# A transformer layer kernel: VectorE's order around the norm's root, the weight joins and the residual wait, other banks for the second feed-forward chunk, one rotation moved

### Which function is being tuned?

```python
def _layernorm(x, axis=-1, eps=1e-05):
    m = jnp.mean(x, axis=axis, keepdims=True)
    v = jnp.var(x, axis=axis, keepdims=True)
    return (x - m) / jnp.sqrt(v + eps)

# x: (8, 512, 512) float32; 16 heads, D_NOPE, D_ROPE, D_V = 128, 64, 128
def attn(hidden_states, ...):
    q = _rmsnorm(hidden_states @ wq_a.T, q_norm_w)
    q = (q @ wq_b.T).reshape(b, s, NH, D_QK)
    kv = hidden_states @ wkv_a.T
    kv_c, k_pe = _rmsnorm(kv[..., :KV_LORA], kv_norm_w), _rope_interleaved(kv[..., KV_LORA:])
    kv_x = (kv_c @ wkv_b.T).reshape(b, s, NH, D_NOPE + D_V)
    q_pe = _rope_interleaved(q[..., D_NOPE:], cos, sin)          # the "rotations"
    scores = einsum('bqhd,bkhd->bhqk', [q_nope, q_pe], [k_nope, k_pe]) * SCALE
    out = einsum('bhqk,bkhd->bqhd', softmax(scores), v).reshape(b, s, NH * D_V)
    return out @ wo.T

def ffn(x, ...):                                                # weights rounded to fp8
    gate = silu(_quantized_matmul(x, gate_w, gate_scale))
    up = _quantized_matmul(x, up_w, up_scale)
    return _quantized_matmul(gate * up, down_w, down_scale)

x = x + attn(_layernorm(x))
x = x + ffn(_layernorm(x))
```

### Which lines change?

`next_norm` keeps five parts, but the step that adds the epsilon goes from part 2 to part 3, and part 4 does the last two Newton steps as before. Parts 3 and 4 now come behind the output adds and `qa_lo` of the heads in which parts 2 and 3 are due. All joins of weight chunks come behind these adds too. The wait for the residual's load moves from before head 1's maxima to before its first output add. The second chunk's gate and up products go to banks BO and BT. The first chunk is made in two halves of 256 columns instead of 384 and 128. Five rotations (`N_ROT_FFN`) stay in the feed-forward part, three come around heads 0 and 1; SyncE waits for them before head 1's transposes.

```diff
@@ -74,6 +74,7 @@
 N_CT = NH + 1
 CHUNK_QT, CHUNK_KT, CHUNK_ROT = 2, 4, 5
 N_ROT = 2 * NT
+N_ROT_FFN = 5
 
 RSQRT_MAGIC = 0x5F3759DF
 RSQRT_OPS = 12
@@ -272,8 +273,14 @@
         def latents_order(setup):
             return [(w, t) for t in range(NT) for w in "qk"] if setup else LATENTS
 
+        def GBANK(c):
+            return BO if c == 1 else BQ
+
+        def UBANK(c):
+            return BT if c == 1 else BC
+
         def rot_buf(n, setup):
-            return (ROT_FFN if setup or n < N_ROT - 2 else ROT_HEADS)[:, n % 2]
+            return (ROT_FFN if setup or n < N_ROT_FFN else ROT_HEADS)[:, n % 2]
 
         block = ctx.enter_context(nc.Block())
 
@@ -391,6 +398,8 @@
                 for i in range(NH):
                     if i == 6:
                         sp.wait_ge(s["qpel"], (b + 1) * N_ROT)
+                    if i == 1 and not first:
+                        sp.wait_ge(s["rot"], (b + 1) * 2 * N_ROT)
                     head(i, base, i % 2, ahead=i < NH - 2)
                     if i == 0 and not first:
                         sp.wait_ge(s["stored"], b * (16 * NT))
@@ -630,11 +639,12 @@
                     pe.wait_ge(s["kb"], 1)
                     pe.wait_ge(s["w_lo"], SETUP_N)
                 else:
-                    rotated_ahead(b, N_ROT - 2)
+                    rotated_ahead(b, N_ROT_FFN)
                 scores(b, 0, 0)
                 absorb(2, base + 2)
                 if not first:
-                    rotated_ahead(b, N_ROT - 1)
+                    for n in range(N_ROT_FFN + 1, N_ROT):
+                        rotated_ahead(b, n)
                 head_step(b, 0, 1)
                 with pe.Fori(1, NH // 2 - 1) as pair:
                     head_step(b, pair, 0)
@@ -682,12 +692,9 @@
 
                 def first_gate_up():
 
-                    pe.wait_ge(s["xth"], u * NT + NT - 1)
-                    pe.wait_ge(s["xtl"], u * NT + NT - 1)
-                    for c0, c1 in ((0, 3 * P), (3 * P, S)):
-                        if c0:
-                            pe.wait_ge(s["xth"], u * NT + NT)
-                            pe.wait_ge(s["xtl"], u * NT + NT)
+                    for c0, c1 in ((0, 2 * P), (2 * P, S)):
+                        pe.wait_ge(s["xth"], u * NT + c1 // P)
+                        pe.wait_ge(s["xtl"], u * NT + c1 // P)
                         for w, dst in ((WG, BQ), (WU, BC)):
                             for k in range(NK):
                                 for p in range(2):
@@ -698,8 +705,9 @@
 
                 def gate_up(c):
                     n = b * NF + c
-                    for w, dst, freed in ((WG, BQ, "gt"), (WU, BC, "ft")):
-                        pe.wait_ge(s[freed], n)
+                    for w, dst, freed in ((WG, GBANK(c), "gt"), (WU, UBANK(c), "ft")):
+                        if c >= 2:
+                            pe.wait_ge(s[freed], n if c > 2 else n - 1)
                         for k in range(NK):
                             for p in range(2):
                                 m = pe.matmul(dst[:, :], lhsT=w[:, k, tile(c)], rhs=XT[:, p, k, :],
@@ -726,6 +734,7 @@
                         down(c - 2)
                     if not last:
                         if c == CHUNK_QT:
+                            pe.wait_ge(s["ft"], b * NF + 2)
                             q_transposes(b + 1, 0, BO)
                             q_transposes(b + 1, 1, BT)
                         if c == CHUNK_QT + 1:
...
@@ -890,10 +899,11 @@
                 probs(base, 0, True)
                 qa_hi(base + 2, 0)
                 if not first:
-                    rot_hi(b, N_ROT - 2)
+                    rot_hi(b, N_ROT_FFN)
                 probs(base + 1, 1, False)
                 if not first:
-                    rot_hi(b, N_ROT - 1)
+                    for n in range(N_ROT_FFN + 1, N_ROT):
+                        rot_hi(b, n)
                 qa_hi(base + 3, 1)
                 if first:
                     for i in range(2, NH - 2):
...
@@ -1061,7 +1071,7 @@
 
             def next_norm(b, part):
 
-                done = (0, 2, 4, 10, 15, 22)[part]
+                done = (0, 2, 4, 9, 15)[part]
                 ch = Chain(dve, "ln1_chain", b * LN1_N + done)
                 ve, y, t = rs_v[:, 0:NT], rs_y[:, 0:NT], rs_t[:, 0:NT]
 
@@ -1080,8 +1090,8 @@
                     for k in range(NT):
                         ch.add(dve.bn_aggr(mv[:, k, :], bn[:, k, :]))
                     ch.wait()
+                elif part == 3:
                     ch.link(dve.tensor_scalar(ve, mv[:, :, 1], EPS_LN, None, ALU.add))
-                elif part == 3:
                     ch.link(dve.tensor_scalar(t.bitcast(I32), ve.bitcast(I32), 1, None, ALU.logical_shift_right))
                     ch.link(dve.tensor_scalar(y.bitcast(I32), t.bitcast(I32), -1.0, float(RSQRT_MAGIC), ALU.mult, ALU.add))
                     newton()
@@ -1089,7 +1099,7 @@
                     newton()
                     newton()
                     ch.link(dve.tensor_scalar(rs_x[:], y, XS, None, ALU.mult))
-                assert done + ch.n == (2, 4, 10, 15, 22)[part]
+                assert done + ch.n == (2, 4, 9, 15, 22)[part]
 
             def latents_norm(a):
                 dve.wait_ge(s["ssq"], (a + 1) * 2 * NT)
@@ -1212,16 +1222,18 @@
                     round_chunk(c)
                 maxima(g)
                 sums_of_head(g - 1, 1 - par)
-                if part is not None:
+                if part in (0, 1, 2):
                     next_norm(b, part)
                 context(n - 1, slice(0, S))
-                if chunks:
-                    join_chunk(chunks[0])
+                if i == 1:
+                    dve.wait_ge(s["ld_res"], b * NH + 16)
                 for t in range(NT):
                     add_out(g - 1, t)
                 if ahead:
                     qa_lo(g + 2, par)
-                for c in chunks[1:]:
+                if part in (2, 3):
+                    next_norm(b, part + 1)
+                for c in chunks:
                     join_chunk(c)
 
             def attention(b, last, first):
@@ -1229,19 +1241,20 @@
                 if first:
                     qa_lo(base + 1, 1)
                 else:
-                    rot_products(b, N_ROT - 2, RBANK[0])
+                    rot_products(b, N_ROT_FFN, RBANK[N_ROT_FFN % 2])
                 maxima(base)
                 qa_lo(base + 2, 0)
                 if not first:
-                    rot_products(b, N_ROT - 1, RBANK[1])
-                    rot_lo(b, N_ROT - 2)
-                dve.wait_ge(s["ld_res"], base + 16)
+                    rot_products(b, N_ROT_FFN + 1, RBANK[(N_ROT_FFN + 1) % 2])
+                    rot_lo(b, N_ROT_FFN)
+                    rot_products(b, N_ROT_FFN + 2, RBANK[N_ROT_FFN % 2])
                 head_step(1, b, 1)
                 if not first:
-                    rot_lo(b, N_ROT - 1)
+                    for n in range(N_ROT_FFN + 1, N_ROT):
+                        rot_lo(b, n)
                 start = 2 if first else 3
                 for i in range(2, NH):
-                    part = i - start if 0 <= i - start < 5 and not last else None
+                    part = i - start if 0 <= i - start < 4 and not last else None
                     head_step(i, b, i % 2, ahead=i < NH - 2, chunks=chunks_of(i) if first else (), part=part)
 
             def last_of_attention(b):
@@ -1270,13 +1283,13 @@
                     n, par = b * NF + c, c % 2
                     dve.wait_ge(s["th"], n + 1)
 
-                    dve.scalar_tensor_tensor(out=GT[:, par, :], in0=TH[:, par, :], scalar=1.0, in1=BQ[:, :],
+                    dve.scalar_tensor_tensor(out=GT[:, par, :], in0=TH[:, par, :], scalar=1.0, in1=GBANK(c)[:, :],
                                              op0=ALU.add, op1=ALU.mult).then_inc(s["gt"], 1)
                     dve.wait_ge(s["gt"], n + 1)
                     dve.wait_ge(s["gu"], 2 * n + 2)
                     if c >= 2:
                         dve.wait_ge(s["fl"], n - 1)
-                    dve.scalar_tensor_tensor(out=FT[:, par, :], in0=BC[:, :], scalar=usc[:, c:c + 1],
+                    dve.scalar_tensor_tensor(out=FT[:, par, :], in0=UBANK(c)[:, :], scalar=usc[:, c:c + 1],
                                              in1=GT[:, par, :], op0=ALU.mult, op1=ALU.mult).then_inc(s["ft"], 1)
 
                 for c in range(NF):
...
@@ -1389,13 +1402,14 @@
             def attention(b, last, first):
                 base = b * NH
                 if not first:
-                    rotate(b, N_ROT - 2)
+                    rotate(b, N_ROT_FFN)
                 start = 6 if first else 7
                 stg = STG_FIRST if first else STG
                 for i in range(NH):
                     head(base + i, i % 2)
                     if i == 0 and not first:
-                        rotate(b, N_ROT - 1)
+                        for n in range(N_ROT_FFN + 1, N_ROT):
+                            rotate(b, n)
```

(12 more changed lines are left out.)

### Where does the old version spend its time?

How to read it: one execution, slowest core, us unless ns; L and a number is a source line. 1 busy time by engine, 2 the same in 40 slices (tenths; PEclk the granted TensorE clock), 3 DMA queues, 4 the chain that set the end, 5 groups by cost and what they waited for, 6 DMA issues and landing times.

```text
span 2474.0 us, 36762 instructions
## 1 busy us (share of the span) xinstructions
PE 2277.5 (92%) x11120; PEld 1045.6 (42%) x11120; DVE 1675.8 (68%) x3431; ACT 1068.3 (43%) x2328; POOL 920.4 (37%) x601
## 2 busy tenths in 40 slices
PE   6887789899998999999999999999999999999978
PEld 4333244334543345343543345433454334434433
DVE  6687674687747776487755877468774777647762
ACT  4465642445334443344433454344533444334532
POOL 0325213445143541435234452344514354243422
PEclk8999999999999999999999999999999999999999
DMA  6355620556116460265505562065611656026530
GB/s 232 77 122 120 137 46 5 130 94 123 29 29 133 92 121 5 64 126 95 95 3 110 97 115 56 5 131 93 122 30 29 131 95 120 5 65 108 106 67 18
DMA packets 661331, 209.22 MB, mean 85 GB/s; under 512 B 643024, under 2 KB 643280, under 8 KB 660176
## 3 DMA queue, kind: packets, MB, share of 16 engines
q1 hardware_dynamic: 661200, 207.59, 41.0%
HBM read 40.78 MB, written 8.39 MB: 20 GB/s over the span
## 4 chain that ended last, share of the span: by engine, by line
PE 70%; DVE 15%; ACT 5%; issue 4%; DMA 3%; SPq 3%; POOL 0%; DVEq 0%; POOLq 0%; ACTq 0%
PE bank L705 11%; PE bank L264 8%; PE bank L265 7%; PE bank L266 7%; PE scores L715 6%; PE scores L558 4%; PE scores L266 4%; PE scores L264 4%; PE scores L265 4%; PE bank L569 3%; PE bank L570 3%; PE bank L571 3%; ACT arena L869 2%; PE scores L555 2%; DMA arena<-x 2%
## 5 line engine op out<-in xcount | busy, mean ns | idle before, releaser
L1372 POOL TENSOR_TENSOR arena<-arena 128x1024 f16<-128x1024 f32 x256 | 544.5, 2127 | 858.0 <-ACT arena L871 858.0
L869 ACT ACTIVATE arena<-scores,shift 128x512 f32<-128x512 f32 x512 | 357.2, 698 | 692.6 <-DVE shift L1186 681.3
L1206 DVE SCALAR_TENSOR_TENSOR arena<-bank,rden,arena 128x512 f32<-128x512 f32 x512 | 352.8, 744 | 142.7 <-PE bank L266 142.6
L1184 DVE TENSOR_REDUCE mx<-scores 128x1 f32<-128x512 f32 x512 | 353.5, 690 | 66.8 <-DMA arena<-x 50.6
L871 ACT ACTIVATE arena<-scores,shift 128x512 f16<-128x512 f32 x512 | 358.4, 700 | 0.0
L705 PE MATMUL bank<-arena,WFF 128*128 128x512 f16 x1408 | 318.2, 379 | 16.8 <-DVE arena L1273 16.8
L264 PE MATMUL bank<-WVO,arena 128*128 (+1 forms) x512 | 202.3, 395 | 102.9 <-DVE arena L987 74.8
L1406 POOL TENSOR_TENSOR arena<-arena 128x512 f16<-128x512 f32 x96 | 114.0, 1187 | 463.9 <-ACT arena L925 463.9
L987 DVE SCALAR_TENSOR_TENSOR arena<-bank,arena 128x512 f16<-128x512 f32 (+2 forms) x304 | 198.8, 658 | 70.3 <-ACT arena L862 45.2
L705 PEld LDWEIGHTS bank<-arena,WFF 128*128 128x128 f16 x1408 | 136.2, 98 | 179.4 <-DVE arena L1273 21.9
L265 PE MATMUL bank<-WVO,arena 128*128 (+1 forms) x512 | 202.1, 395 | 0.0
(11 more groups left out here) (160 smaller groups left out, 3555.4 us busy)
## 6 DMA issues: line engine op xcount, KB each, us to landing
arena<-arena SPq DMA_TRANSPOSE x664, 3.2
arena<-w_ffn SPq DMA_DIRECT2D x24, 384.0 KB, 3.7
arena<-x SPq DMA_DIRECT2D x8, 1024.0 KB, 5.7
out<-arena SPq DMA_DIRECT2D x32, 256.0 KB, 2.2
arena<-x SPq DMA_DIRECT2D x14, 512.0 KB, 4.4
WFF<-w_o SPq DMA_DIRECT2D x4, 1024.0 KB, 19.0
arena<-w_nope SPq DMA_DIRECT2D x4, 768.0 KB, 14.4
arena<-down_scale SPq DMA_DIRECT2D x8, 256.0 KB, 3.5
```

Source lines behind the costliest of these rows:

```text
L869: act.activation(P32[:, t, :], SC[:, t, :], ACT.Exp, scale=EXP_SCALE, bias=shift[:, t:t + 1], accum_out=esum[:, par, t:t + 1]).then_inc(s[ ...
L1184: dve.tensor_reduce(mx[:, t:t + 1], SC[:, t, :], AX_X, ALU.max).then_inc(s["mxr"], 1)
L1206: dve.scalar_tensor_tensor(out=XR[:, t, :], in0=OBANK[t][:, :], scalar=rden[:, t:t + 1], in1=XR[:, t, :], op0=ALU.mult, op1=ALU.add).then_ ...
L1372: pool.tensor_tensor(PL[:, par, two, :], P32[:, two, :], PH[:, par, two, :], ALU.subtract).then_inc(s["pl"], 1)
```

### How long did it take before?

| what | value |
|---|---|
| median of 3 runs | 2476.05 us (2474.95 to 2476.18) |
| profiled execution: time, span | 2475.89 us, 2474.0 us |
| TensorE busy | 2277.5 us (92%) |
| VectorE busy | 1675.8 us (68%) |
| ScalarE, GpSimd busy | 1068.3 us (43%), 920.4 us (37%) |
| share of the chain that ended last: PE, DVE, ACT, issue, DMA | 70%, 15%, 5%, 4%, 3% |
| mean granted TensorE clock | 0.978 |
| 230 to 330 us (heads of batch 0): TensorE busy, VectorE busy, clock | 79.28 us, 71.86 us, 0.93 |
| 1045.49 us: VectorE idle before head 1's first maximum, for the residual's load | 6.96 us |
| 1120 to 1129 us (a middle batch): TensorE busy, clock | 5.50 us, 0.81 |
| 1257 to 1312 us (its feed-forward part): TensorE busy, clock | 55.00 us, 1.00 |

### Did it help?

Change in run time: -4.7%.

The kernel after takes 2358.7 us (median of 4 runs, 2357.04 to 2359.87) against 2476.03 us before (4 runs too). The ratio is 0.9527, with a 95% interval of 0.951 to 0.9543.

What follows compares the result with a forecast made beforehand. TensorE was taken to set the pace, busy 2277.5 of 2474.0 us. Gains of 30, 31, 12 and 8 us summed to 81, a little less for new collisions: predicted 2400 us, range 2378 to 2430.

Steps and rivals of the forecast that it cites:

- Heads 0 and 1 with the rotation: Around head 1's maxima: the residual wait leaves them and a rotation moves into TensorE's gap; 4.5 us, seven times: 31 us.
- The norm's links: Three heads carrying norm parts 2 to 4: links behind the adds return about 5 of 7.5 us, six times: 30 us.
- Feed-forward: Gate product's waits (16.8 us): other banks remove most, third chunk then waits for VectorE; 1.5 us, eight times: 12 us.
- Batch 0: Waits for output adds behind a join (25.8 us): joins come back as late maxima, so 8 us gained.
- The sentence on the slower side: Norm links and joins delay the next head's maxima; SyncE's new wait holds head 1's transposes: about 2490 us, chance 0.03.

### Why was the prediction wrong?

The main cause of the gain is VectorE's order: TensorE had stood for norm links that GpSimd's subtractions held up, and for a load that the work behind the wait did not need. Moving the norm's later links alone took 40 us (2476.2 to 2436.0 us), and moving the wait for the residual alone took 29 us (to 2447.1 us). With six rotations in the feed-forward part again the new kernel took 16.9 us more, and with the second chunk's old banks 11.3 us more (12 and 7 us when each is set against the kernel before run beside it). The kernel fell by 117 us; the prediction had 76, a sum of 81 us with 5 taken off. Its direction and its four places were right; three of its terms were too small and one too large. The largest miss, 23 us, is heads 0 and 1, where the price of the lower clock was left out; the next, 11 us, is the norm, where held instructions were taken for long ones.

- **Heads 0 and 1 with the rotation, 31 us predicted, 54 measured.** It was right that VectorE's wait of 6.96 us for the residual made TensorE's gap, and that a rotation could fill what is left of it. The step that failed was the size, 4.5 us a batch, taken from 4.9 us of idle time. Heads 0 to 2 fell by 5.7 us a batch while taking in 1.94 us more matmuls, and the feed-forward part lost 2.0 us: 7.7 us a batch, seven times. In these heads TensorE's idle time, a mean of the six middle batches, fell from 5.67 to 0.41 us, 5.3 us less. The other 2.4 us is busy time: 32.93 us before, and 32.52 us after with 1.94 us more matmuls in it. The same matmuls took longer before, where 12 us of the stretch had a granted clock of 0.86; it is 1.00 after. With the wait moved alone the idle time was still 2.12 us, for head 0's transposes; the moved rotation lies there now.
- **The norm's links, 30 us predicted, 40.6 measured in the trace.** The step that failed was the length of the later parts, some 4 and 5 us, and the backlog of 2 to 4 us drawn from it. They were that long only while GpSimd's subtraction held single links: two of the seven last links took 2.04 and 2.06 us instead of 0.16. In the new place six links take 1.2 us and seven 1.3 us. They fit into VectorE's 3 us of spare time, the backlog does not come, and the three heads fall from 41.1 us to plain ones of 11.22. Dummy links put at the old place showed the cause: seven that read PSUM and SBUF took 1.31 us and cost no time, seven that read SBUF twice took 5.10 us and made their head 4.0 us longer.
- **Feed-forward, 12 us predicted, 18 measured.** The mechanism was right but for one place: the wait for VectorE that was forecast for the third chunk came at the fourth, 0.68 us. With the second chunk's old banks TensorE waits 1.85 us before the second and third chunks instead, and the stretch is 1.4 us a batch longer. Some 0.85 us more a batch (4.29 less 2.04 for the rotation and 1.40) goes with the first chunk's two halves: with them and the old banks, the waits before the first and second chunks were 0.73 and 0.63 us, for 1.33 and 1.06 before. The prediction gave all this 1.5 us; it is 2.25.
- **Batch 0, 8 us predicted, 3.8 measured** in its first fifteen heads (226.96 to 223.15 us). TensorE's waits there went from 26.6 us for adds and 15.2 for contexts to 37.3 for contexts. The joins were to come back as late row maxima and give 8 us. They came back as late contexts, and of 41.8 us of waits only 4.5 went.
- **The sentence on the slower side** named norm links that delay the next head's maxima, and SyncE's new wait for the rotations. With the norm's move alone the head behind the links took 11.47 us for 11.22, a quarter of a microsecond. The rotation moved alone did make the kernel slower, by 17 us, but in heads 3 to 8: in head 6 a norm link came 0.09 us behind GpSimd's start and was held for 2.05 us.
- **The clock over the whole kernel.** The span's loss to a lower clock fell from 54 to 31 us (span times what is missing to full clock), 24 of the 117 us. The prediction counted it in the norm heads (their 7.5 us over three plain heads hold 5.3 us of waits) and left it out in heads 0 and 1.

### What carries over to other kernels?

A row's duration is not an instruction's own time. Where the same small VectorE instruction shows 0.16 us in one place and 2.04 in another, look at what GpSimd does in that stretch before costing a move: the piece may shrink fourfold in its new place. A gap on the busiest engine is worth its idle time and what the lower clock added to the work around it (5.3 and 2.4 us a batch here). Test a move into a gap together with what makes the gap, since alone it may cost: here 17 us more alone, and some 12 to 17 us less as part of the whole. And ask of every wait whether the instruction behind it needs what it waits for: the maxima did not need the residual.

### What did the runs show of the hardware?

A VectorE link with two SBUF inputs that starts inside a GpSimd subtraction of SBUF data ends with it, within 0.03 us. Of the 21 instances of one link in the kernel before, the 12 that started inside a subtraction took 2.04 to 2.07 us and the other 9 took 0.16: a mean of 1242 ns, against 162 after, where none starts inside one. A link of the same kind and size with one input in PSUM is not held (1.31 us for seven). Links with a single SBUF input were held too: the integer step that starts Newton's iteration had a mean of 1776 ns before and 170 after (6 of its 7 instances were held). Not every such instruction is: a reciprocal of four numbers that read SBUF started 0.12 to 0.14 us into such a subtraction six times in the kernel after and took 0.18 us, as elsewhere. The two groups in the kernel before, by line (busy us, mean ns, idle):

```profile
L1070 DVE SCALAR_TENSOR_TENSOR rs_t<-rs_t,rs_v 128x4 f32<-128x4 f32 x21 | 26.1, 1242 | 0.7
...
L1086 DVE TENSOR_SCALAR rs_y<-rs_t 128x4 int32<-128x4 int32 x7 | 12.4, 1776 | 0.2
```

The same instructions after, where their lines are L1080 and L1096:

```profile
L1080 DVE SCALAR_TENSOR_TENSOR rs_t<-rs_t,rs_v 128x4 f32<-128x4 f32 x21 | 3.4, 162 | 0.7
...
L1096 DVE TENSOR_SCALAR rs_y<-rs_t 128x4 int32<-128x4 int32 x7 | 1.2, 170 | 0.2
```

The held time counts as VectorE's busy time, so a high busy share can hide a standstill. And a shift of 0.1 us between two engines decided whether a link was held; with that, head 6 went from 12.58 to 16.16 us in all six middle batches.
